# Reordering the hand-written tail of a fused attention, state-space and expert kernel: two small products right behind their input, expert scalings between the silu products, and the skip product ahead of the last loop

## The chip, the cores and the metric

The kernel runs on all eight cores of one Trainium2 chip, with two of the sixteen batch rows on each core and no traffic between cores. The metric is the device time of the slowest core, in microseconds. Everything below is told on the clock of one profiled execution, in microseconds from the start of the span of core 5, the slowest core.

## The reference, cut to what matters

For each batch row of 512 tokens by 128 channels the reference does two layers. Layer 0 is an eight-head attention plus a gated product in 4-bit values. Layer 1, on the normalised result, is a state-space block plus a mixture of eight experts:

```
xi, z  = split(xn @ in_w)                    # 256 channels each
xs     = silu(conv4(xi))
xp     = xs @ xproj_w                        # 1 column for dt, 16 for B, 16 for C
delta  = softplus(xp[:, :1] * dt_w + dt_b)
h      = exp(delta * A[n]) * h + (delta * B[n] * xs)      # a scan over time, n = 0..15
y      = sum_n C[n] * h  +  xs * D           # xs * D is the skip product
out    = (y * silu(z)) @ out_w
experts: out += w_e * (W3_e @ (silu(W1_e x) * (W2_e x)))  # e = 0..7, top 2 of 8
```

## The kernel before, in words

A core does batch 0 and then batch 1, and overlaps layer 1 of batch 0 with layer 0 of batch 1. What is left after that is a tail in which batch 0's scan ends and batch 1's layer 1 runs by itself. The order of work in the tail is written by hand. `TAIL` is a tuple of names; behind it come sixteen rounds of `STATE` and the tuple `END`. Together they make the list `one_b`, and **every engine walks the same list and issues its own share of each name**, in that order. So a name's place in `TAIL` fixes its place in every engine's queue, and an engine with no share in a name is not touched by moving it.

The names that matter here, with the engine and the line of the profile:

- `w1`: one half expert's first product on PE (L1282), then its silu on ACT (L934). There are twenty, and they come in pairs.
- `xs`: the activated convolution on DVE (L1759). PE waits for it in `xp` (L1264), the 32 rows of B and C, and in `dt` (L1258), the product that softplus reads.
- `bc`: ACT copies the result of `xp` out of PSUM (L893). SP then writes it to DRAM and reads each row back to all partitions, two rows for each state n.
- `xa0`, `xa1`: ACT scales the tokens by the weight of expert 0 or 1 (four instructions, L944) and PE turns them (L1360). `xb0`, `xb1`: ACT copies the turned tile out (L950). PE's share of `xa1` waits for `xb0`, since both use one bank.
- `soft_set`, `soft`: ACT loads the softplus table (L882), makes delta in two halves (L886) and loads the table of exponentials (L888). `delta`, `u`: DVE multiplies delta by xs in two halves (L1764).
- `s2_14` to `s2_17`: the last states of batch 0 on DVE (scan L1836, product with B L1843, product with C L1847), and on PE the sums that complete y of batch 0 (L1375, L1378). The first of these writes the banks that `xa0` and `xa1` were turned in, and so waits for `xb1`.
- `b_epi1`: DVE gates y of batch 0 (L1869) and then clears one column of that pair of banks (L1871), which batch 1 uses for its decays. `b_out`: PE multiplies by `owT` (L1421), ACT copies (L961), PE turns back (L1428) and DVE adds (L1855).
- `b_skip`: ACT multiplies xs by D in two halves (L956, waiting for both halves of `u`), and PE starts y in two banks with the result (L1387). PE's sums `y_halves` of each state (L1399) are queued behind it.

In the rounds of `STATE`, state k of batch 1 takes: ACT's exponential of the decay (L914, into one pair of banks, so it waits for the scan before), DVE's scan, DVE's product with C, PE's `y_halves`, a half expert's `w3` (L1328) and `w2` (L1317) on PE and `m_g` (L1778) on DVE, and in turn `xa` or `xb` of experts 2 to 7. The product with B is on GpSimd (L688). `hst` has two buffers, so the scan of state k waits until PE has summed state k-2:

```
elif k >= 2:
    dve.wait_ge(y1_summed, k - 1)
```

`SKIP_AFTER = ("s1", 2)` puts `b_skip` behind ACT's second exponential, inside the rounds.

Of the kernel before, what the change touches and what calls it, by code (L numbers as in the profile page):

```python
# [68 lines left out]
UNITS_FROM = {"w2": 2, "mg": 1, "w3": 2}  # L69
STATE = ("s1", "s2", "w3", "w2", "mg", "xw")  # L70

SKIP_AFTER = ("s1", 2)


END = (("s1", 16), "mg", ("s2", 16), ("b_experts", 0), "w3", "w3", ("s2", 17), ("b_gate", 0),
       ("b_out_half", 0), ("b_out_half", 1), ("b_store", 0))
# [8 lines left out]
TAIL = ("m1_11", "s1_11", "x1_norm", "m2_11", "s2_11", "xn2T", "s1_12", "s1_13", "s1_14", "s1_15", "s1_16", "silu_set", "w1", "w1",  # L85
# [5 lines left out]


def program(nc, x, attn_q, attn_o, w_gate, w_up, w_down, in_wT, xproj_wT, dt_wT, out_wT, conv_w, cols, A_log, WgT_in, w1T, w2T,
# [18 lines left out]
    with ctx:  # L112
        def sb(name, shape, dt=F32):
            return ctx.enter_context(nc.sbuf_tensor(name, shape, dt))
# [56 lines left out]
        one_b, unit_parts = [], ("w1", "w2", "mg", "w3")  # L171
        of_unit = {part: iter(range(MOVED + NU)) for part in unit_parts}

        def unit_part(part):
            return [(part, j) for j in islice(of_unit[part], 1)]


        for p in TAIL:
            if p in unit_parts:
                one_b += unit_part(p)  # L180
            elif p[0:3] in ("s1_", "s2_", "m1_", "m2_"):
                one_b.append((p[0:2] + "_before", int(p[3:])))
            elif p[0:2] in ("xa", "xb"):
                one_b.append((p[0:2], int(p[2:])))
            else:
                one_b.append((p, "before") if p in ("spare", "silu_set", "b_epi1", "b_out", "b_epi2", "b_epi3") else ("b_pro", p))
        for k in range(NS):
            for part in STATE:
                if part in ("s1", "s2"):
                    one_b += [(part, k)] + [("b_epi2", "before")] * ((part, k) == ("s1", 1))  # L190
                    one_b += [("b_epi3", "before")] * ((part, k) == ("s2", 1))
                elif part == "xw":
                    one_b += [(("xa", "xb")[k % 2], k // 2 + 1)] * (k > 1 and k // 2 + 1 < NE)
                elif k >= UNITS_FROM[part]:
                    one_b += unit_part(part)
                one_b += [("b_skip", 0)] * ((part, k) == SKIP_AFTER)
        for p in END:
            one_b += unit_part(p) if p in unit_parts else [p]
        assert not any(unit_part(part) for part in unit_parts)
# [175 lines left out]
        conv_tanh = Sem("conv_tanh", 1)  # L375
# [100 lines left out]
        sz = sb("sz", [P, NHALF, S])  # L476
        xs = sb("xs", [P, NHALF, S])
        delta = sb("delta", [P, NHALF, S])
        u = sb("u", [P, NHALF, S])
# [1547 lines left out]
```

## Time and profile before

| what | value |
|---|---|
| median of 2 runs | 409.97 us (409.42 to 410.52) |
| the profiled execution | 409.96 us |
| its span on core 5, the slowest | 407.9 us |
| spans of the other cores | 403.8 to 406.9 us |
| mean granted TensorE clock, core 5 | 0.962 |
| busy: PE, DVE, ACT, POOL | 346.7, 316.5, 228.9, 141.7 us |

The difference of 2.06 us between the execution and its span lies around the first and last instruction. PE is busy for 85% of the span and DVE for 78%, but these are means over stages: PE leads in the attention, DVE in the last loop. The granted clock is a share of full speed, so that 1.00 is 2.4 GHz and 0.50 is 1.2 GHz.

### The profile page before, as it was taken

The numbers are of one execution on the slowest core, as the hardware profiler recorded it, in microseconds if no ns is written. First come the engines' busy times: TensorE is split into PE (matmuls) and PEld (weight loads), VectorE is DVE, ScalarE is ACT, GpSimd is POOL, SyncE is SP. The second block draws the span as 40 slices with busy tenths as digits, with TensorE's granted clock in tenths as the row PEclk, the third lists the DMA queues.
The fourth block names the chain that finished last, engine by engine and source line by source line (L and its number), as shares of the span: only waits on it lengthen the run. The fifth ranks groups of instructions, "written<-read, shape, count | busy, mean of one in ns | idle before, by whom it ended". The sixth has DMA issues, their size and how long they took to land.

```text
span 407.9 us, 3894 instructions; the slowest of 8 cores (403.8 to 407.9 us)
## 1 busy us (share of the span) xinstructions
PE 346.7 (85%) x1209; PEld 194.9 (48%) x1209; DVE 316.5 (78%) x505; ACT 228.9 (56%) x441; POOL 141.7 (35%) x99
## 2 busy tenths in 40 slices
PE   2778989987997987999799898937996677999987
PEld 2456656655645644454455454414432233444435
DVE  2389446786237588378979899999999858999997
ACT  0466776865716675886567787263545544545430
POOL 2026331279502111415413121332301017788860
PEclk9898999999999996999989999997999998999999
DMA  7910000000000000432022322632201476656400
GB/s 180 318 62 2 1 26 2 0 0 2 0 0 3 0 0 26 118 97 38 20 73 81 77 65 87 75 86 62 68 20 51 62 202 79 151 120 138 106 0 27
DMA packets 13492, 25.76 MB, mean 63 GB/s; under 512 B 1688, under 2 KB 3032, under 8 KB 13088
## 3 DMA queue, kind: packets, MB, share of 16 engines
q1 hardware_dynamic: 12416, 24.85, 25.5%
q10 hardware_dynamic: 1056, 0.67, 0.6%
q8 instruction: 10, 0.16, 0.2%
q14 instruction: 10, 0.08, 0.1%
HBM read 24.84 MB, written 0.67 MB: 63 GB/s over the span
## 4 chain that ended last, share of the span: by engine, by line
DVE 35%; PE 31%; issue 11%; ACT 10%; POOL 6%; DMA 5%; ACTq 1%; DVEq 0%; SPq 0%; POOLq 0%
DVE hst L1836 13%; PE bank L1187 6%; DVE hst L1847 4%; DMA hb<-in_w_down 4%; PE bank L1110 3%; DVE m_g L1778 3%; PE bank L1399 3%; DVE neg_max L1641 2%; DVE xs L1810 2%; ACT Pb L831 2%; PE bank L1102 2%; PE bank L1104 2%; PE bank L1103 2%; PE bank L1149 2%; PE bank L1282 2%
## 5 line engine op out<-in xcount | busy, mean ns | idle before, releaser
L1187 PE MATMUL bank<-PT,VO 128*128 128x512 f32 x128 | 67.5, 618 | 2.8 <-ACT PT L783 2.7
L1641 DVE TENSOR_REDUCE neg_max<-bank 128x1 f32<-128x512 f32 x64 | 43.8, 685 | 23.8 <-PE bank L1104 23.2
L831 ACT ACTIVATE Pb<-bank,neg_max 128x512 f32<-128x512 f32 x64 | 44.5, 695 | 16.1 <-DVE neg_max L1641 16.1
L1102 PE MATMUL bank<-xnT_hi,GT_hi 128*128 128x512 f32 x64 | 42.3, 660 | 8.9 <-ACT Pb L831 8.0
L678 POOL TENSOR_TENSOR xs<-xs,hst 128x512 f32<-128x512 f32 x13 | 16.5, 1273 | 89.7 <-DVE hst L1847 89.7
L1110 PE MATMUL bank<-ident,Pb 128*128 128x128 f32 x256 | 40.5, 283 | 8.3 <-DVE GT_lo L1607 4.3
L665 POOL TENSOR_TENSOR Pb<-Pb,rsum 128x512 f32<-128x512 f32 x20 | 23.9, 1196 | 60.8 <-DVE rsum L1646 60.8
L1110 PEld LDWEIGHTS bank<-ident,Pb 128*128 128x128 f32 x256 | 32.3, 145 | 25.2 <-issue 15.8
L783 ACT ACTIVATE PT<-bank 128x512 f32<-128x512 f32 x64 | 38.2, 597 | 3.6 <-PE bank L1110 3.4
L1836 DVE TENSOR_TENSOR_SCAN hst<-bank,dBx 128x1024 f32<-128x1024 f32 x15 | 34.3, 2285 | 1.6 <-PE bank L1399 1.5
L914 ACT ACTIVATE bank<-delta,A_c 128x1022 f32<-128x1022 f32 x16 | 17.9, 1117 | 28.6 <-DVE hst L1836 23.9
L688 POOL TENSOR_TENSOR dBx<-u,BCs 128x1024 f32<-128x1024 f32 x9 | 30.6, 3398 | 7.0 <-DVE hst L1836 6.9
L1399 PE MATMUL bank<-hst,ident 128*128 128x512 f32 x64 | 31.3, 610 | 1.8 <-DVE hst L1847 1.8
L840 ACT ACTIVATE Pb<-Pb,rsum 128x512 f32<-128x512 f32 x44 | 32.1, 729 | 0.0
L1847 DVE TENSOR_TENSOR hst<-hst,BCs 128x1024 f32<-128x1024 f32 x25 | 30.5, 1220 | 0.3
L1836 DVE TENSOR_TENSOR_SCAN hst<-dA,dBx 128x1024 f32<-128x1024 f32 x12 | 30.1, 2506 | 0.0
L688 POOL TENSOR_TENSOR dBx<-u,Pb 128x1024 f32<-128x1024 f32 x6 | 19.3, 3221 | 29.2 <-DVE dBx L1843 25.3
L1104 PE MATMUL bank<-xnT_hi,GT_lo 128*128 128x512 f32 x64 | 25.7, 402 | 0.0
L1103 PE MATMUL bank<-xnT_lo,GT_hi 128*128 128x512 f32 x64 | 25.6, 400 | 0.0
L1102 PEld LDWEIGHTS bank<-xnT_hi,GT_hi 128*128 128x128 f32 x64 | 12.5, 196 | 25.3 <-issue 16.7
L1187 PEld LDWEIGHTS bank<-PT,VO 128*128 128x128 f32 x128 | 20.8, 198 | 7.8 <-issue 7.1
L922 ACT ACTIVATE m_th<-bank 128x512 f32<-128x512 f32 x12 | 7.2, 597 | 24.8 <-PE bank L1282 24.8
(273 smaller groups left out, 724.3 us busy)
## 6 DMA issues: line engine op xcount, KB each, us to landing
BCs<-rows SPq DMA_DIRECT2D x25, 512.0 KB, 5.1
Pb<-rows SPq DMA_DIRECT2D x7, 512.0 KB, 7.4
wB<-rows SPq DMA_DIRECT2D x8, 256.0 KB, 3.3
W1T<-in_W SPq DMA_DIRECT2D x1, 1024.0 KB, 9.6
W2T<-in_W SPq DMA_DIRECT2D x1, 1024.0 KB, 12.8
W3T<-in_W SPq DMA_DIRECT2D x1, 1024.0 KB, 15.6
VO<-in_attn_q SPq DMA_DIRECT2D x1, 576.0 KB, 6.3
VO<-in_attn_o SPq DMA_DIRECT2D x1, 576.0 KB, 8.2
```

What stands on the lines that cost most here:

```text
L688: pool.tensor_tensor(dBx[:, k % 2], u[:], bc_of(k, b)[:, 0:1, :].broadcast_to([P, NHALF, S]), ALU.mult).then_inc(dBx_ready.sem, 1)
L783: act.activation(dst, part(tp_bank(use, a)), ACT.Copy).then_inc(tp_sem(use, a), 1)
L831: act.activation(Pb[:, p % 4, :], lg_bank(f"s{p}", a)[:], ACT.Exp, bias=neg_max[:, p % 4:p % 4 + 1], accum_out=psum_row[:, p % 4:p % 4 + 1 ...
L1102: pe.matmul(q, lhs_hi, rhs_hi, start=True, stop=False)
L1103: pe.matmul(q, lhs_hi, rhs_lo, start=False, stop=False)
L1104: return pe.matmul(q, lhs_lo, rhs_hi, start=False, stop=True)
L1110: ins = pe.transpose(q[:, t * P:(t + 1) * P], src(t), ident[:])
L1187: ins = pe.matmul(YA[:], VO[:, m, h * P:(h + 1) * P], PT[:, h % 2, m, :], start=(h == 0 and m == 0), stop=(h == NH - 1 and m == NT - 1))
L1399: pe.matmul(Y_tail[m][:], ident[:], hst[:, k % 2, m, :], start=False, stop=(k == NS - 1)).then_inc(summed, 1)
L1641: dve.tensor_reduce(neg_max[:, s % 4:s % 4 + 1], lg_bank(f"s{s}", a)[:], AX.X, ALU.max, negate=True).then_inc(max_ready.sem, 1)
L1836: dve.tensor_tensor_scan(flat(hst[:, k % 2]), flat(dA_of(k, b)), flat(dBx[:, k % 2]), 0.0, ALU.mult, ALU.add).then_inc(scan_done.sem, 1)
L1847: dve.tensor_tensor(hst[:, k % 2], hst[:, k % 2], bc_of(k, b)[:, 1:2, :].broadcast_to([P, NHALF, S]), ALU.mult).then_inc(hC_ready.sem, 1)
```

## The change

Three things move, and no instruction is added or taken away.

- `xp` and `dt` come right behind `xs`, ahead of `xa0`. Before, `xa0` came ahead of `xs` and a pair of `w1` stood between, and `dt` came behind `xa1`. `bc` follows `xa0`.
- `xb0` and `xa1` come together behind the next pair of `w1`, so that the pairs now stand between the scalings.
- `b_skip` leaves the rounds and stands behind `u`, ahead of `b_epi1` and `b_out`.

```
-SKIP_AFTER = ("s1", 2)
...
-        "ztanh", "taps_2", "w1", "w1", "taps_3", "conv_tanh", "weights", "s2_13", "w1", "w1", "mg", "w3", "w1", "w1", "xa0", "sz",
-        "xb0", "w1", "w1", "xs", "xp", "bc", "xa1", "dt", "w1", "w1", "xb1", "soft_set", "soft", "s2_14", "s2_15", "w2", "w2",
-        "s2_16", "s2_17", "delta", "u", "b_epi1", "b_out")
+        "ztanh", "taps_2", "w1", "w1", "taps_3", "conv_tanh", "weights", "s2_13", "w1", "w1", "mg", "w3", "w1", "w1", "sz", "xs",
+        "xp", "dt", "xa0", "bc", "w1", "w1", "xb0", "xa1", "w1", "w1", "xb1", "soft_set", "soft", "s2_14", "s2_15", "w2", "w2", "s2_16",
+        "s2_17", "delta", "u", "b_skip", "b_epi1", "b_out")
...
+            elif p == "b_skip":
+                one_b.append((p, 0))
...
-                one_b += [("b_skip", 0)] * ((part, k) == SKIP_AFTER)
```

By engine: PE's order goes from `w1 w1 xa0 w1 w1 xp xa1 dt w1 w1` to `w1 w1 xp dt xa0 w1 w1 xa1 w1 w1`. ACT's goes from `w1 w1 xa0 xb0 w1 w1 bc xa1 w1 w1 xb1` to `w1 w1 xa0 bc w1 w1 xb0 xa1 w1 w1 xb1`. DVE's and GpSimd's orders and SP's queue stay as they are, since `sz`, `xs` and what follows keep their order on DVE and SP walks a list of its own.

## Rows read from the trace of the kernel before

**Rows 1.** Span and mean granted clock of two cores

```profile
core 0: 406.9 us, clock 0.962
core 5: 407.9 us, clock 0.962
```

**Rows 2.** Core 5, last loop by stretch: length, busy PE, PEld, DVE, ACT, POOL

```profile
339.00:360.70 21.70, 21.70 (x53) 9.88 (x54) 20.02 (x15) 10.60 (x20) 16.11 (x6) 0.92 0.68 132
360.70:397.00 36.30, 34.87 (x90) 14.99 (x88) 35.99 (x28) 15.82 (x25) 29.50 (x9) 1.00 0.41 88
```

**Rows 3.** Core 5, chain that ended last: start, length, what

```profile
324.80 1.95 PE bank L1375 x4
...
332.01 1.22 DVE xs L1869
```

**Rows 4.** Core 5, timeline of PE: start, length, line, operation, idle before

```profile
309.64 1.88 PE L1282 MATMUL bank<-xn,W1T 128*128 128x512 f32 x4
313.37 0.66 PE L1360 MATMUL bank<-ident,m_s 128*128 128x128 f32 x4 [1.85 <-ACT m_s L944]
313.86 1.88 PE L1282 MATMUL bank<-xn,W1T 128*128 128x512 f32 x4
315.68 1.90 PE L1264 MATMUL bank<-PT,xpT 128*32 128x512 f32 x4
319.48 0.66 PE L1360 MATMUL bank<-ident,m_th 128*128 128x128 f32 x4 [1.91 <-ACT m_th L944]
319.98 1.88 PE L1258 MATMUL bank<-PT,dtT 128*128 128x512 f32 x4
321.69 1.88 PE L1282 MATMUL bank<-xn,W1T 128*128 128x512 f32 x4
...
330.02 1.88 PE L1378 MATMUL bank<-hst,ident 128*128 128x512 f32 x4
333.29 1.98 PE L1421 MATMUL bank<-xs,owT 128*128 128x512 f32 x4 [1.39 <-DVE xs L1869]
335.96 0.66 PE L1428 MATMUL bank<-ident,xqT 128*128 128x128 f32 x4 [0.69 <-ACT xqT L961]
338.90 3.47 PE L1387 MATMUL bank<-PT,ident 128*128 128x512 f32 x4 [2.29 <-ACT PT L956]
342.17 2.10 PE L1399 MATMUL bank<-hst,ident 128*128 128x512 f32 x4
```

**Rows 5.** Core 5, timeline of ACT, same columns

```profile
318.17 1.26 ACT L944 ACTIVATE m_th<-xn,gl 128x128 f32<-128x128 f32 x4
...
324.11 0.59 ACT L950 ACTIVATE VO<-bank 128x512 f32<-128x512 f32 x1
...
327.48 1.28 ACT L888 ACT_TABLE_LOAD   x1
...
338.05 1.32 ACT L956 ACTIVATE PT<-PT,cols_c 128x512 f32<-128x512 f32 x2
```

**Rows 6.** Core 5, timeline of DVE, same columns

```profile
309.74 1.22 DVE L1759 SCALAR_TENSOR_TENSOR PT<-dA,PT 128x1024 f32<-128x1024 f32 x1
...
326.82 1.36 DVE L1764 TENSOR_TENSOR u<-delta,PT 128x512 f32<-128x512 f32 x2 [1.64 <-ACT delta L886]
...
334.67 2.29 DVE L1836 TENSOR_TENSOR_SCAN hst<-bank,dBx 128x1024 f32<-128x1024 f32 x1
...
344.41 2.29 DVE L1836 TENSOR_TENSOR_SCAN hst<-bank,dBx 128x1024 f32<-128x1024 f32 x1 [0.93 <-PE bank L1399]
...
349.14 2.29 DVE L1836 TENSOR_TENSOR_SCAN hst<-bank,dBx 128x1024 f32<-128x1024 f32 x1 [0.58 <-PE bank L1399]
...
353.20 2.28 DVE L1836 TENSOR_TENSOR_SCAN hst<-bank,dBx 128x1024 f32<-128x1024 f32 x1
```

**Rows 7.** Core 5, busy time and granted clock (third column from the right) by microsecond

```profile
318.00:319.00 1.00, 0.00 (x0) 0.00 (x0) 1.00 (x1) 1.00 (x4) 0.00 (x0) 1.00 0.00 0
...
340.00:341.00 1.00, 1.00 (x2) 0.33 (x1) 1.00 (x1) 0.54 (x2) 0.44 (x1) 0.50 1.07 178
```

## The prediction, made before the changed kernel ran

> **What bounds the kernel now.** The first view to read is the list of cores, because the slowest core sets the time: its span is 407.9 us, the profiled execution took 409.96, so 2.06 us lie outside the span [rows 1]. All sums below are made against 409.96; the median of the runs shown, 409.97, is the same number. The change touches only the tail, so the second view is the chain of work that ended last, from 307 us on. The reader should see that until the last loop starts it is not DVE's scan of batch 0 that decides, though DVE is busy there, but PE's queue: products, turns and waits for ACT follow each other up to the sums that complete y of batch 0 (324.80) and DVE's gate at 332.01, behind which the last loop can start [rows 3]. The timelines of PE and ACT show the two holes in that queue: PE waits 1.85 us for the scaled tokens of `xa0` and 1.91 us for those of `xa1` [rows 4]. The third view is the last loop cut in two. From 360.7 on DVE is busy 35.99 of 36.30 us: it is the bound, and nothing on another engine can help. From 339.0 to 360.7 it is busy 20.02 of 21.70, while PE is busy without a gap at a granted clock of 0.92 [rows 2]. So in that stretch PE sets the pace, and the scans at 344.41 and 349.14 wait for PE [rows 6].
>
> **First part: `xp`, `dt` and the scalings.** Work counts are the same, so what is to be found is where PE waits. I rebuild PE's queue from measured distances [rows 4].
>
> The pair of `w1` at 309.64 stays where it is, and a pair lasts 1.82 us (313.86 to 315.68), so `xp` can start at 311.46. Its input, xs, is ready at 310.96 [rows 6]: no wait. A product of four matmuls lasts 1.71 (319.98 to 321.69), so `dt` starts at 313.17 and `xa0` is reached at 314.88. Its scaled tokens were there for a turn at 313.37: the hole of 1.85 us is now filled with `xp` and `dt`. A turn takes 0.49 (313.37 to 313.86), the next pair of `w1` runs from 315.37 to 317.08.
>
> Now `xb0` and `xa1` stand behind that pair on ACT. From the start of a pair to the end of the copy behind its two silus there are 3.01 us (321.69 to 324.70) [rows 4, 5], so `xb0` ends at 318.38. `xa1` starts there, and PE's turn follows its start by 1.31 us (318.17 to 319.48): 319.69. So the second hole grows from 1.91 to 2.61 us. Another turn and pair: 320.19, and 3.01 us later, at 323.20, `xb1` ends. Before, it ended at 324.70. The gain of the part is 1.50 us, nearly the length of `dt`, which left the place between `xa1` and the last pair. `bc` now waits for `xp` ahead of two silus on ACT's queue, but the silus need a pair that starts at 315.37, after `xp` and `dt` have ended, so it holds nobody up.
>
> Does the gain reach the end? The first completing sum moves from 324.80 to 323.30, and the block behind it, up to the gate, is PE alone: 332.01 becomes 330.51 and the first scan goes from 334.67 to 333.17. Next in line would be `u`. Batch 0's scan leaves DVE free at 325.18 (326.82 less its wait of 1.64) [rows 6], delta comes 1.50 earlier, so `u` ends near 326.5, some 4 us ahead of the gate. The transfers of B and C start nearly 4 us earlier with `bc` and are waited for by DVE only after the gate. SP's list is not reordered.
>
> **Second part: the skip product.** In the rounds ACT makes it at 338.05, PE starts with it at 338.90 and needs 3.47 us, because the clock has fallen to 0.50 (1.2 GHz); only then comes the first sum of the loop, at 342.17 [rows 4, 5, 7]. The same shape takes 1.88 at full clock (330.02). The third scan has to wait for that first sum, and DVE's loss in the stretch is 21.70 - 20.02 = 1.68 us [rows 2]. The starts of the scans agree: from 334.67 to 353.20 there are 18.53 us, four rounds at 4.06 (349.14 to 353.20) are 16.24, and of the remaining 2.29 the add of batch 0's result, which stays, takes some 0.6 [rows 6].
>
> In the new place ACT is free after its table load, now ending at 327.26 (327.48 + 1.28 - 1.50), and has nothing to do until the gate; the two multiplies of 1.32 us together end near 328.6 [rows 5]. PE comes to it at about 330.3 and is done at 332.0. `owT`, queued behind, would start at 331.79 and starts 0.2 us late; its result is added on DVE only after the loop's first scan and its product with C, at 336.7 (333.17, 2.29 for the scan [rows 6], 1.22 for a product of the gate's size [rows 3]), and its turn is over near 335.3, so that is covered. If ACT were late, PE would hold `owT`, and then the add, but there is 1.7 us of room. In the loop the first sum then follows the first product with C at once (336.7), the third scan needs it only at 341.9 (333.17, a round of 4.06, the add's 0.6 and another 4.06). What is late next is DVE itself, so the 1.68 us are won whole.
>
> **The unknown: the clock.** With 1.50 + 1.68 = 3.18 the time would be 406.8. But PE's queue gets a longer hole. Before, PE stood from 317.58 to 319.98 with only a turn in it, 2.4 us, and the clock stayed at 1.00; it stood from 335.27 to 338.90 with only a turn, 3.6 us, and then it fell [rows 4, 7]. The new hole, 317.08 to 320.19, is 3.1 us with a turn in it, about in the middle. If the clock falls there, the last pair of `w1` doubles: the price lies between nothing and the 1.6 us that the skip product paid (3.47 - 1.88). It cannot be a gain, since the clock is at its full level there now. The Trainium skill ("TensorE: Matmul & The Clock Gate", Part 1: The HAM clock gate) says that half rate is PE's default and that only recent activity lifts it; the trace agrees, with 0.50 behind the longer hole. By that rule the hole would cost the first part its whole gain.
>
> The eight cores do not run in step (core 0 is 1.0 us shorter at the same mean clock [rows 1]), so I expect some to pay and some not. If core 5 pays nothing, its span becomes 404.7; if core 0 pays 1.6, its span becomes 406.9 - 3.18 + 1.6 = 405.3 and it is the slowest. With the 2.06 outside, that is **407.4 us**, my forecast: a saving of some 2.6 us. A second new hole, from the end of `owT` (333.7) to the first sum (336.7), 3.0 us with a turn, may lower the clock too. Then that sum takes 3.47 and ends near 340.2, against 341.9 when it is needed: no cost.
>
> **Rivals.** *The hole eats the first part.* The slowest core itself pays the 1.6 us, or ACT's order costs as much in another way; then only the loop's 1.68 us are left: 408.3. For it speaks that the hole grows; against it that 2.4 us of rest did nothing. *The loop doesn't give its loss back.* With PE early, another wait could hold the third and fourth scan, GpSimd's product with B or ACT's decay. Only the first part is left then: 409.96 - 1.50 = 408.5. Against it speaks that from 360.7 on, with the same work in each round, DVE never stands still [rows 2]. *Slower.* The clock falls in the new hole and stays down, because the last pair and the wait for `xb1` leave PE with holes, until the block of completing sums. That block is the path to the gate and holds 7.1 us of PE work (324.80 to 331.90). The pair then costs 1.6 and the part of the block that runs at 1.2 GHz another 1.6 to 3.2, so the first part turns from -1.50 into +1.7 to +3.3, and with the loop's -1.68 the sum is 0 to +1.6; if PE then also enters the loop late, the loop's gain goes as well and it is about +2.5. I put this case at 411.0. It decides where the clock stays low for more than the last pair. *The change does nothing* would be the case if DVE's scan of batch 0 were the bound; it is over at 325.18, some 5 us ahead of the new gate, so I give that no chance of its own.
>
> **How the numbers follow.** Chances: forecast, 406.6 to 408.0, 0.56; the hole eats the first part 0.20; the loop gives nothing back 0.08; slower 0.11; a larger gain than the sum 0.05. The likeliest gives 407.4. A range from 405.8 to 409.5 takes in the sum without any price for the clock, a run-to-run spread of half a microsecond on either side, the first three cases and part of the slower one. Two per cent, about what a measurement of this kernel can tell from no change, is 8.2 us here, and no case reaches it: faster 0.02, same 0.96, slower 0.02.
>
> **What would show it.** In the changed profile `xp` should start near 311.5 behind a pair of `w1` without idle time, `xa0` should show no wait, `xa1` a wait of some 2.6 us, the first completing sum should come near 323.3 and the gate near 330.5 on a core whose clock holds. PE's skip product should stand ahead of `owT` and take 1.9 us. In the rounds the scans should be 4.06 us apart from the second on, with no wait for PE. A row with a granted clock of 0.50 between 319 and 324 would show the price. The prediction is wrong if the scans keep a wait for another engine, or if the gate does not move on a core with full clock.

## The result

The changed kernel takes 407.44 us (median of 11 runs), the kernel before 410.37 in the same comparison; both medians include some executions that were over two per cent longer, with a lower granted clock on some cores, and the ratio leaves these out: **0.9924, with a 95% interval from 0.9912 to 0.9936**. On 409.97 that is a saving of 3.1 us (2.6 to 3.6). It is clear of noise and far within two per cent. The forecast of 407.4 and its range hold it; the sum that the forecast started from, 3.18 us, holds it better than the forecast does, and the difference is a step that failed, told below.

The list of cores of the changed kernel: the slowest is now core 7.

```profile
core 6: 403.7 us, clock 0.970
core 7: 404.0 us, clock 0.961
```

The timeline of PE on core 7 answers to [rows 4]; line numbers are one lower, and xs starts at 309.01 here against 309.74 on core 5 before, which has to be taken off before times are compared.

```profile
308.92 1.88 PE L1281 MATMUL bank<-xn,W1T 128*128 128x512 f32 x4
310.73 1.90 PE L1263 MATMUL bank<-PT,xpT 128*32 128x512 f32 x4
312.56 1.98 PE L1257 MATMUL bank<-PT,dtT 128*128 128x512 f32 x4
314.38 0.60 PE L1359 MATMUL bank<-ident,m_s 128*128 128x128 f32 x4
314.82 1.88 PE L1281 MATMUL bank<-xn,W1T 128*128 128x512 f32 x4
319.03 0.66 PE L1359 MATMUL bank<-ident,m_th 128*128 128x128 f32 x4 [2.33 <-ACT m_th L943]
319.52 1.88 PE L1281 MATMUL bank<-xn,W1T 128*128 128x512 f32 x4
322.62 1.96 PE L1374 MATMUL bank<-xs,ident 128*128 128x512 f32 x4 [1.22 <-issue]
...
329.56 1.88 PE L1386 MATMUL bank<-PT,ident 128*128 128x512 f32 x4
331.28 1.88 PE L1420 MATMUL bank<-xs,owT 128*128 128x512 f32 x4
333.85 0.65 PE L1427 MATMUL bank<-ident,xqT 128*128 128x128 f32 x4 [0.69 <-ACT xqT L960]
336.11 1.98 PE L1398 MATMUL bank<-hst,ident 128*128 128x512 f32 x4 [1.60 <-DVE hst L1846]
```

The wait ahead of `xa0` is gone: five rows follow each other without one. The wait ahead of `xa1` has grown from 1.91 to 2.33. The first completing sum (L1374) starts 13.61 us behind the start of xs, against 15.06 before (324.80 - 309.74), and the skip product (L1386) stands ahead of `owT` and takes 1.88. DVE's timeline answers to [rows 6]:

```profile
329.83 1.23 DVE L1868 TENSOR_TENSOR xs<-bank,sz 128x1024 f32<-128x1024 f32 x1 [3.83 <-PE bank L1377]
...
332.50 2.29 DVE L1835 TENSOR_TENSOR_SCAN hst<-bank,dBx 128x1024 f32<-128x1024 f32 x1
...
341.22 2.28 DVE L1835 TENSOR_TENSOR_SCAN hst<-bank,dBx 128x1024 f32<-128x1024 f32 x1
...
345.28 2.28 DVE L1835 TENSOR_TENSOR_SCAN hst<-bank,dBx 128x1024 f32<-128x1024 f32 x1
...
349.34 2.28 DVE L1835 TENSOR_TENSOR_SCAN hst<-bank,dBx 128x1024 f32<-128x1024 f32 x1
```

The gate starts 20.82 us behind xs (22.27 before): 1.45 us saved. From the first to the fifth scan there are 16.84 us (18.53 before): 1.69 saved, and no scan carries a wait. These two distances are the same on all eight cores of either kernel to 0.02 us, but for the stretch on core 1 before, which is 18.29. The start of xs, by contrast, differs between the cores of the kernel before by 4.1 us, from 305.62 to 309.74, so the time of a single execution says little of the tail. The two distances are therefore what the experiments are read by: **gate** is its start behind the start of xs, **stretch** is from the first to the fifth scan. From the fifth scan on nothing changed.

### The profile page after: what moved, and what is told of

It reads as the page before. It is cut to its first block, busy times and chain, and to the rows that moved or that the text cites. A ratio compares the mean times of both kernels' runs of the same rounds, so it can differ in the third digit from the quotient of the medians.

```text
span 404.0 us, 3894 instructions; the slowest of 8 cores (401.7 to 404.0 us)
## 1 busy us (share of the span) xinstructions
PE 345.6 (86%) x1209; PEld 193.1 (48%) x1209; DVE 316.0 (78%) x505; ACT 228.9 (57%) x441; POOL 142.8 (35%) x99
## 4 chain that ended last, share of the span: by engine, by line
PE 38%; DVE 35%; issue 10%; ACT 10%; POOL 4%; DMA 2%; ACTq 1%; DVEq 0%; SPq 0%
DVE hst L1835 14%; PE bank L1186 7%; PE bank L1281 4%; DVE m_g L1777 4%; PE bank L1109 3%; DVE hst L1846 3%; PE bank L1101 3%; DVE neg_max L1640 3%; PE bank L1103 2%; PE bank L1102 2%; ACT Pb L830 2%; PE bank L1148 2%; DVE xs L1809 2%; DMA VO<-in_attn_q 2%; PE bank L1316 2%
## 5 line engine op out<-in xcount | busy, mean ns | idle before, releaser
L1101 PE MATMUL bank<-xnT_hi,GT_hi 128*128 128x512 f32 x64 | 43.3, 677 | 9.4 <-ACT Pb L830 8.5
L1109 PE MATMUL bank<-ident,Pb 128*128 128x128 f32 x256 | 39.4, 277 | 8.3 <-DVE GT_lo L1606 4.3
```

What stands on the lines that cost most here:

```text
L1101: pe.matmul(q, lhs_hi, rhs_hi, start=True, stop=False)
L1109: ins = pe.transpose(q[:, t * P:(t + 1) * P], src(t), ident[:])
```

## The experiments

**The two parts alone.** First the new order with the skip product in its old place:

```
-        "s2_17", "delta", "u", "b_skip", "b_epi1", "b_out")
+        "s2_17", "delta", "u", "b_epi1", "b_out")
...
+                one_b += [("b_skip", 0)] * ((part, k) == SKIP_AFTER)
```

> The first part alone: the new order of xp, dt and the scalings, with the skip product in its old place inside the rounds. Theory (the parts are independent and add up): from the start of xs to the gate it takes 20.8 us as in the changed kernel, against 22.3 before; from the first to the fifth scan 18.5 as before; the time falls by 1.45 us against before. Rival (the skip product has to move for the first part to count, because PE comes to the loop no earlier ready): the gate comes at 20.8 but the stretch from the first to the fifth scan grows by about as much, and the time falls by under 0.5 us.

The gate came at 20.82 to 20.84 on every core, as in the changed kernel: the first part is worth its 1.45 us by itself. The time was 407.89 us (407.37 to 408.11), against 408.70 and 409.04 for the kernel before; no interval could be made, so the time decides nothing here. But neither theory had what the stretch did. It was 18.53 on two cores, 19.70 on one and **16.84 on five**, where the skip product, in its old place behind the same wait, took 1.95 us. PE's timeline on core 0 of this kernel, where the clock held:

```profile
329.22 1.98 PE L1421 MATMUL bank<-xs,owT 128*128 128x512 f32 x4 [1.39 <-DVE xs L1869]
331.89 0.66 PE L1428 MATMUL bank<-ident,xqT 128*128 128x128 f32 x4 [0.69 <-ACT xqT L961]
334.84 1.95 PE L1387 MATMUL bank<-PT,ident 128*128 128x512 f32 x4 [2.29 <-ACT PT L956]
336.63 1.88 PE L1399 MATMUL bank<-hst,ident 128*128 128x512 f32 x4
```

PE's on core 3, where it fell, and behind it the third scan in DVE's timeline of the same core:

```profile
333.89 3.75 PE L1387 MATMUL bank<-PT,ident 128*128 128x512 f32 x4 [2.29 <-ACT PT L956]
337.44 3.00 PE L1399 MATMUL bank<-hst,ident 128*128 128x512 f32 x4
```

```profile
340.57 2.29 DVE L1836 TENSOR_TENSOR_SCAN hst<-bank,dBx 128x1024 f32<-128x1024 f32 x1 [2.11 <-PE bank L1399]
```

The wait of 2.29 us ahead of the skip product is the same on both cores; where the clock fell, the third scan paid 2.11 us. So the loss of the loop is not fixed to the place of the skip product.

Then the skip product moved, with the old order:

```
-        "s2_16", "s2_17", "delta", "u", "b_epi1", "b_out")
+        "s2_16", "s2_17", "delta", "u", "b_skip", "b_epi1", "b_out")
...
-                one_b += [("b_skip", 0)] * ((part, k) == SKIP_AFTER)
```

> The second part alone: the skip product behind u, with the old order of xp, dt and the scalings. Theory: the gate stays at 22.3 us behind the start of xs, the stretch from the first to the fifth scan falls from 18.5 to 16.8, PE's skip product takes 1.9 instead of 2.8 to 3.6, and the time falls by 1.7 us. Rival (the skip product only swaps its wait for one of owT behind it): PE's owT starts late by the 1.7 us of the skip product, the add of batch 0's result holds DVE in the first round, and the time falls by under 0.5 us.

The gate stayed at 22.27 to 22.29, the stretch was 16.83 or 16.84 on all cores and the skip product took 1.88. The time was 407.34 to 409.60 us, which decides nothing by itself: the highest is the profiled execution, whose slowest core starts xs only at 311.11. The rival is out by the rows: `owT` starts late by no more than the 0.2 us foreseen, and the add carries no wait. The clock fell all the same on four of the eight cores, now at the loop's first sum. On core 0:

```profile
337.40 0.66 PE L1427 MATMUL bank<-ident,xqT 128*128 128x128 f32 x4 [0.69 <-ACT xqT L960]
339.65 3.65 PE L1398 MATMUL bank<-hst,ident 128*128 128x512 f32 x4 [1.60 <-DVE hst L1846]
```

It took 3.65 us instead of 1.98, and the third scan still came without a wait. The two parts add up: 1.45 and 1.69 make the 3.14 of the changed kernel.

**Is it the place or the clock?** The kernel before, with PE kept at work in the wait ahead of the skip product:

```
                pe.wait_ge(t1_free[1], (MOVED + NU) // 2)
+                for _ in range(2):
+                    pe.matmul(Y_tail[0][:], ident[:], xn2T[b][:], start=True, stop=True)
```

> The kernel before with nothing moved; PE only makes two products more (its result is overwritten by the skip product) in the wait ahead of the skip product in the rounds. Theory (the loop's loss is the clock's, not the place's): with PE at work in that wait the skip product takes 1.9 us on every core instead of 2.8 to 3.6, the stretch from the first to the fifth scan falls from 18.5 to 16.8 us, the gate stays at 22.3 behind the start of xs, and the time falls by 1.7 us, as much as with the skip product moved. Rival (the skip product stands in the way wherever the clock is, since the first sum is queued behind it): the stretch stays above 17.6 us and the time falls by less than 0.9 us.

```profile
335.50 0.66 PE L1430 MATMUL bank<-ident,xqT 128*128 128x128 f32 x4 [0.69 <-ACT xqT L961]
335.99 1.88 PE L1386 MATMUL bank<-xn,ident 128*128 128x512 f32 x4
338.35 1.98 PE L1389 MATMUL bank<-PT,ident 128*128 128x512 f32 x4 [0.48 <-ACT PT L956]
```

With 1.9 us of useless work (L1386) the skip product took 1.98 on all eight cores (2.82 to 3.56 before), the stretch was 16.83 or 16.84 on all of them, and the gate stayed at 22.27. The time was 0.9956 of before (0.9928 to 0.9985), 1.8 us less. So the whole 1.69 us were the clock's, as the five cores with a stretch of 16.84 in the first experiment already had it. Moving the skip product helps because it takes PE's work out of the place in which a fallen clock is on the path.

**What makes the first part's gain?** The kernel before with one name moved:

```
-        "xb0", "w1", "w1", "xs", "xp", "bc", "xa1", "dt", "w1", "w1", "xb1", "soft_set", "soft", "s2_14", "s2_15", "w2", "w2",
+        "xb0", "w1", "w1", "xs", "xp", "dt", "bc", "xa1", "w1", "w1", "xb1", "soft_set", "soft", "s2_14", "s2_15", "w2", "w2",
```

> The kernel before with one name moved: dt stands right behind xp, ahead of bc and xa1; xs, the scalings and the skip product stay where they were. Theory (the first part's gain is the 1.71 us of dt, which left the place between xa1 and the last pair and fills a wait): dt fits into the 1.91 us that PE waits for xa1, the gate comes at 20.6 to 20.8 us behind the start of xs, and the time falls by 1.4 to 1.7 us, as much as the whole new order. Rival (the gain comes from xp and xs standing earlier, so that xa0 finds no wait): the gate stays within 0.3 us of 22.3 and the time does not move.

PE's timeline on core 1 shows `dt` (L1258) in what was a wait of 1.91, and the turn of `xa1` behind it without any:

```profile
314.03 1.90 PE L1264 MATMUL bank<-PT,xpT 128*32 128x512 f32 x4
315.86 1.98 PE L1258 MATMUL bank<-PT,dtT 128*128 128x512 f32 x4
317.84 0.65 PE L1360 MATMUL bank<-ident,m_th 128*128 128x128 f32 x4
```

The gate came at 20.55 to 20.56, 1.72 us earlier than before and 0.27 earlier than in the changed kernel. So the gain is `dt` leaving the place ahead of the last pair, and the rest of the new order costs 0.27 us of it. The wait of 1.85 us ahead of `xa0` is still there in this kernel (at 311.72 on core 1), so filling it, as the new order does, was not needed for the gain. The stretch was 16.84 on five cores and 18.52 to 19.83 on three, as in the first experiment. The time was 406.56 us (406.24 to 407.20).

**Would a longer hole have paid the clock's price?** The changed kernel with five small copies on ACT that nobody reads, so that PE stands longer ahead of `xa1`:

```
        def xa(e, b):
...
+                if e == 1:
+                    for i in range(5):
+                        act.activation(aside[:, i, :], xn2[:, 0, 0:72], ACT.Copy, scale=gl[:, 9, 0, e:e + 1])
```

> The changed kernel with five small copies more on ACT (nobody reads them) ahead of the scalings of expert 1, so that PE stands some 1.0 to 1.5 us longer ahead of xa1: the hole from the end of the pair to the next pair grows from 2.8 to about 4 us. Theory A (the price that the prediction feared is real, and the changed kernel's hole was just too short for it): the clock falls in or behind the hole on most cores, and on those the first completing sum comes later than 13.6 behind the start of xs by the copies' time and another 0.8 to 1.6 us. Theory B (a hole here doesn't bring the clock down, as PE has work right ahead of it and behind it): the clock stays at 1.00 on all cores, the first completing sum and the gate come later by the copies' time alone, 14.6 to 15.1 and 21.8 to 22.3, and the time grows by as much over the changed kernel.

On cores 2 and 3 of this profile, whose mean clock of 0.962 and 0.966 is that of the other profiles, the gate came at 24.78. The other six, at 0.896 to 0.926, are not used, and the same kernel ran again:

> The kernel with the longer hole ahead of xa1 once more, since in its first profile six cores ran with a disturbed clock elsewhere. Theory A, as two undisturbed cores of the first run have it: on more than half of the cores the clock falls about where the hole ends, the last pair of w1 and the first completing sum run in part at 1.2 GHz, and the gate comes 24 to 25 us behind the start of xs there, 1.2 of it from the copies and some 2 to 3 from the clock; on the others it comes at 22.05. Theory B: the gate comes at 22.05 on every core that isn't disturbed.

The hole between the pairs grew from 2.82 us (316.70 to 319.52 in the changed kernel) to 4.06 (314.89 to 318.95 on core 0 here):

```profile
313.01 1.88 PE L1285 MATMUL bank<-xn,W1T 128*128 128x512 f32 x4
318.46 0.66 PE L1363 MATMUL bank<-ident,m_th 128*128 128x128 f32 x4 [3.56 <-ACT m_th L947]
318.95 2.84 PE L1285 MATMUL bank<-xn,W1T 128*128 128x512 f32 x4
323.01 3.71 PE L1378 MATMUL bank<-xs,ident 128*128 128x512 f32 x4 [1.22 <-issue]
326.56 1.88 PE L1381 MATMUL bank<-hst,ident 128*128 128x512 f32 x4
```

The busy time by stretch on the same core, granted clock third from the right:

```profile
315.00:318.00 3.00, 0.00 (x0) 0.00 (x0) 3.00 (x3) 3.00 (x10) 0.00 (x0) 1.00 0.94 106
320.00:323.00 3.00, 1.79 (x3) 0.23 (x2) 2.62 (x2) 1.75 (x4) 0.00 (x0) 0.50 0.31 118
323.00:326.00 3.00, 2.99 (x4) 1.45 (x5) 0.96 (x2) 2.97 (x4) 0.00 (x0) 0.50 0.55 100
327.00:329.00 2.00, 2.00 (x6) 0.94 (x5) 0.00 (x0) 1.32 (x2) 0.00 (x0) 1.00 1.04 179
```

On one core the clock held and the gate came at 22.05, later than 20.82 by the copies' 1.23 alone. On seven it fell: the gate came at 24.77 to 24.79 on five, at 23.76 and 25.69 on the others, so the clock cost 1.7 to 3.6 us. On core 0 the clock fell while the last pair ran, which took 2.84 us instead of 1.88, and was still at 1.2 GHz for the first completing sum (3.71 instead of 1.96). The time was 1.0023 of before (1.0008 to 1.0039): the gain of the whole change, and a little more, was gone, 1.23 us of it to the copies and the rest to the clock. Theory A holds, with a price above what it gave.

**A better order.** The changed kernel with both scalings ahead of the pairs:

```
-        "xp", "dt", "xa0", "bc", "w1", "w1", "xb0", "xa1", "w1", "w1", "xb1", "soft_set", "soft",
+        "xp", "dt", "xa0", "bc", "xa1", "xb0", "w1", "w1", "xb1", "w1", "w1", "soft_set", "soft",
```

> The changed kernel with both scalings ahead of the two pairs of w1, and the copy of the second between the pairs: xa0, bc, xa1, xb0, w1 w1, xb1, w1 w1. Theory (the hole of 2.3 us in front of xa1 and the 1.2 us in front of the first completing sum are both ACT's silus standing ahead of what PE waits for): both holes shrink to under 1.0 us together, the first completing sum comes at about 10.7 us behind the start of xs instead of 13.6, the gate at about 17.9 instead of 20.8, held there by batch 0's last product with C; the time falls by a further 2.5 to 3.0 us against the changed kernel. Rival (softplus now stands behind two pairs of silus and u behind that, or PE finds the silus late): the gate comes no earlier than 20 us and the time is within 1 us of the changed kernel.

```profile
312.52 1.98 PE L1257 MATMUL bank<-PT,dtT 128*128 128x512 f32 x4
314.35 0.60 PE L1359 MATMUL bank<-ident,m_s 128*128 128x128 f32 x4
315.72 0.63 PE L1359 MATMUL bank<-ident,m_th 128*128 128x128 f32 x4 [0.78 <-ACT VO L949]
316.19 3.69 PE L1281 MATMUL bank<-xn,W1T 128*128 128x512 f32 x8
319.72 1.88 PE L1374 MATMUL bank<-xs,ident 128*128 128x512 f32 x4
```

Of the two holes one wait of 0.78 us is left, the first completing sum came 10.75 us behind xs and the gate at 17.88 on all cores, as expected. What holds the gate there is not batch 0's last product with C, as the expectation had it: on core 0 that ends at 324.41, and PE comes to the last sum only at 324.87, from the product ahead of it and without a wait. The time was 403.07 us. A second comparison of the same kernel:

> The kernel with both scalings ahead of the pairs once more, for an interval. From its first run it should be 5 to 6 us faster than the kernel before and 3 to 4 us faster than the changed one; if the first run was luck, no more than 4 us faster than before.

It took 403.35 us, **0.9848 of before (0.9809 to 0.9886)**: 6.2 us less, about twice the gain of the change.

## Why the prediction was right, and where it was not

**The first part** was costed at 1.50 us and measured at 1.45, alone and in the whole. The rebuilt queue was close in each step: `dt` at 3.43 us behind xs (measured 3.55), `xa1` at 9.95 (10.02), the first completing sum at 13.56 (13.61), the gate at 20.77 (20.82). The reason given, `dt` leaving the place ahead of the last pair, is shown by the kernel that moves `dt` alone. The wait at `xa1` was put at 2.6 and measured at 2.33, since the pair ahead of it was rebuilt with a length of 1.71 where its row has 1.88, and the turn came 4.21 us behind the start of that pair, not 4.32. The pair itself started 0.2 us later than rebuilt (5.81 us behind xs, not 5.63).

**The second part** was costed at 1.68 us and measured at 1.69, alone and in the whole. Its covers held: ACT made the product at 326.60 in time that was free, `owT` lost 0.2 us that nobody waited for, and DVE was next in line. What was read as one thing, the place with a clock that happened to be low in it, the runs took apart: at full clock the skip product costs nothing in its old place either.

**The price of the clock failed.** The prediction expected some cores to pay for the hole ahead of `xa1` and raised the forecast from 406.8 to 407.4. In the profile of the changed kernel no core paid, nor did any in the first experiment, which has the same hole. The term of 0.6 us measured 0. The hole was also shorter than the 3.1 us foreseen, 2.82. That the forecast lies so near the median of 407.44 is luck: the measured ratio on 409.97 is 406.9, a tenth from the sum without the term.

**The rivals.** *The hole eats the first part* and *slower* did not happen, but their mechanism is real: at 4.06 us seven of eight cores paid, two stages long on core 0, as the slower case had it. *The loop doesn't give its loss back* is out, since no scan waits. The second hole, ahead of the loop's first sum, was said to lower the clock at no cost; core 2 of the changed kernel shows just that, with a first sum of 3.45 us and a third scan without a wait, and so do four cores of the second experiment. The Trainium skill ("TensorE: Matmul & The Clock Gate", Part 1: The HAM clock gate) has half rate as PE's default and activity as what lifts it; the trace agrees behind the hole of 4.06 us, with 0.50 on core 0. The price that the prediction drew from that rule, the whole gain of the first part, was not paid at 2.82.

## What to carry to other kernels

Where all engines walk one order, look in the bound engine's queue for a piece that is ready early and queued late, and for a wait ahead of it that it fits into; one moved name brought the gate 1.72 us earlier, the whole new order of the prologue 1.45. Before blaming the place of a step for a stall, read the granted clock of its rows: here two useless products saved the same 1.69 us of the stretch as moving the step. Then clear the holes themselves, by putting what PE waits for ahead of what it doesn't.

## What the runs showed of the hardware that was not expected

The length of PE's rest does not decide by itself whether the clock falls. The wait from `owT` to the skip product, 3.6 us with one turn in it, brought the clock down on all eight cores of the profile of before, but on only three of eight in the first experiment and three of eight with `dt` alone moved, where it has the same length. A hole of 2.82 us ahead of `xa1` brought it down on none of sixteen cores, one of 4.06 on seven of eight. But 2.82 is not shown to be safe: the second hole, 2.95 us from `owT` to the loop's first sum, brought the clock down on one core of eight in the changed kernel, on four of eight with the skip product alone moved, and on none of sixteen in the two profiles of the better order. Each of these counts is from one profiled execution of eight cores or from two. Why the same rest ends differently stays open; nothing here tried it.

The fall need not lie inside the rest. On core 0 of the kernel before PE came back to work at 337.96, the granted clock from 338.00 to 338.50 was still 1.00, and from 339.00 to 339.50 it was 0.50. On core 7 of the kernel with the longer hole it was 0.51 from 316 to 317, with PE still at rest. So the rows behind a rest have to be read as well as those in it.

A fall can cost more than the stage that it hits: behind the hole of 4.06 us part of the last pair and the first completing sum on core 0 ran at 1.2 GHz, with a wait of 1.22 us between them, and this cost the gate 2.7 us; the dearest core, core 7, lost 3.6.
